# New orders of work within a tile for the third layer's attention and feed-forward stage

## Chip, cores and metric

One Trainium2 chip; the program runs on all 8 of its cores. The metric is the device time of the slowest core in microseconds. TensorE is called PE here, VectorE DVE, ScalarE ACT, GpSimd POOL and SyncE, which issues the DMAs, SP.

## The reference

Four gated layers, each `x = x + s * silu(ffn(layernorm(x)))`. The change lies in the third. Its s is a two-way Mamba block; its gate is a stack of six local-attention and feed-forward layers with the residual inside:

```python
for i in range(DEPTH):                       # 6
    x = attn_layer(shift_tokens(x), Wqkv[i], q_scale[i], k_scale[i], Wo[i]) + x
    x = ffn_layer(shift_tokens(x), ln_g[i], ln_b[i], W1[i], b1[i], W2[i], b2[i]) + x

# attn_layer: 16 heads of 64; q, k = l2norm(q)*qs, l2norm(k)*ks, then scaled rotary;
# attention over windows of 32 tokens and the window before; out @ Wo
# ffn_layer: layer norm, a, gate = split(xn @ W1 + b1); a * gelu(gate) @ W2 + b2
```

The scan of the Mamba block, which the same stage carries, is for each of 2 directions and 16 states

```python
hc = dA_t * hc + dBx_t
y  = einsum('bdn,bn->bd', hc, C_t)           # summed over the states
```

## The kernel before

`l2_ffn_stage` (line 1644) works on the 512 tokens of the core in tiles of 128: `TILES` = 4, `DEPTH` = 6, so `M` = 24 tiles, numbered m = 4 d + t. In each engine's block stand small functions, one for a step of tile m, and a function `slot(m)` that lists them with an offset each; `all_tiles` calls slot for m from -3 to M + 5. A step whose tile does not exist does nothing. An engine does its steps in exactly that order. Between engines, semaphores set the order, waited for inside each step. The slots are thus a software pipeline written out by hand: several tiles are in flight, and the same step name appears on different engines at different offsets.

The steps of tile m, in the order of the data:

- PE `turn_y` transposes the residual y; ACT `shift_copies` writes it as xsT, shifted by a token in one half. `turn_y(m)` waits until tile m - 3 has its final y.
- PE `project(m, k)` makes queries (0), keys (1) and values (2), in PSUM banks 0 and 1 for queries and values, 2 and 3 for keys. ACT `squares(m, k)`, DVE `norms(m, k)` (a reduction and a maximum), POOL `inverse_norms(m, k)` (a power), DVE `normalize(m, k)`, POOL `cosines(m, k)`, DVE `swap(m, k)` (two products over half heads) and `rotate(m, k)` (their sum) give rotated queries and keys. POOL `scaled_rotary` makes the rotary tables of the next depth once per depth, when the argument is tile t = 2.
- PE `turn_qk(m, k)` transposes them; ACT `copy_q`, `copy_k` copy them out, `copy_values` the values to `vt`, from where SP `move_values(m)` moves them by three DMAs to `vw`.
- Four quads i of heads and query blocks: PE `scores(m, i)`, DVE `maxima`, ACT `exps`, DVE `inverse_sums`, POOL `scale`, PE `turn`, DVE `copy_probs`, PE `pv`, ACT `copy_outputs`. All quads use PSUM bank 4 for the scores, 5 for the turned probabilities, 6 for the outputs, so scores of one quad wait for the exponentials of the one before.
- PE `mix` (output weights), DVE `mix_out` (adds y), PE `shift`, DVE `moments_of`, POOL `inverse_deviation`, DVE `normalize_shifted`, PE `turn_xn2`, ACT `affine`, PE `gates`, ACT `gelu` (with a table load on either side), PE `halves`, DVE `gate_hidden`, PE `feed`, POOL `add_bias`, DVE `feed_out`, which writes the tile's final y (line 2252) and counts `y_ready`.

The 32 scans are spread over the tiles: `scan_of(m, c)` gives a scan to j = 2 m + c unless j % 3 is 2. Each has ACT `decay`, DVE `scan_in`, `scan`, `scan_out`, POOL `scan_sum` (`add_up`). Its two rows of B and C are broadcast to all partitions by two DMAs, `spread_rows`, 256 KB each, into one of two buffers. `spread_rows(s + 2)` waits for `scan_out` of scan s.

SP's loop runs over m: move the values of tile m (waits for their copy); at t = 0 load the next depth's query and key weights, at t = 1 its other weights (into one of two slots: for depth d + 1 both wait until all four tiles of depth d - 1 have counted `y_ready`, in `free_slot`); then the rows of the scans that follow those of tile m - 1. SP waits in order, so a wait holds everything behind it.

## Time and profile before

| | before |
|---|---|
| median of 3 runs | 1295.86 us (1294.33 to 1296.59) |
| the profiled execution | 1293.75 us |
| its span on the slowest core | 1291.6 us |
| spans of the 8 cores | 1279.6 to 1291.6 us |
| busy, whole span | PE 78%, DVE 64%, ACT 53%, POOL 48% |
| granted PE clock, mean | 0.89 of full |

The changed stage begins near 424 us and ends near 1151 us on the slowest core. Busy time of an engine in a stretch is the sum of its instructions there; the timeline gives each instruction's start and duration, and in brackets how long its engine stood idle before it and what ended that. Instructions of an engine overlap by some 0.1 us, so starts and not ends are to be subtracted. PE clock is given as a share of full speed.

### The profile page before, as it was taken

The page shows a single profiled execution, that of the slowest core. Times are in us where ns is not written, and L with a number is a line of the kernel's source. Part 1 is how long each engine was busy: PE and PEld are TensorE (multiplying, and loading weights), DVE is VectorE, ACT ScalarE, POOL GpSimd, SP SyncE. Part 2 cuts the span into 40 slices and gives each one's busy share as a digit, 9 for nine tenths or more (in the row PEclk, how much of TensorE's full clock was granted, in tenths as well). Part 3 has the DMA queues.
Part 4 walks back from the last instruction along what each step waited for, and adds up shares of the span by engine and source line. Part 5 has one row for each costly group of instructions (what it writes and reads, how often), then busy time and mean ns, then how long its engine had stood idle before and what let it go on. Part 6 is the DMA issues. An engine that isn't in the chain of part 4 may idle for free. (4 is left out here: it accounts for less than half of the span.)

```text
span 1291.6 us, 22785 instructions; the slowest of 8 cores (1279.6 to 1291.6 us)
## 1 busy us (share of the span) xinstructions
PE 1004.6 (78%) x8091; PEld 705.0 (55%) x8091; DVE 829.4 (64%) x1566; ACT 687.2 (53%) x1843; POOL 615.2 (48%) x393
## 2 busy tenths in 40 slices
PE   3789994889973268888878888787888888744797
PEld 2456673356651136555656666565655666642575
DVE  2645552245543478888888889879868888633353
ACT  1555562367754045565665655565555556521475
POOL 1512231023321256877787687769657777411000
PEclk9799998789997588999898989989889989866798
DMA  4100000400001532224401621433063221105000
GB/s 130 68 1 2 2 1 2 138 2 1 2 1 33 140 108 42 50 70 102 114 28 39 168 58 38 98 88 78 2 143 82 54 58 42 42 17 168 6 1 5
DMA packets 36631, 71.76 MB, mean 56 GB/s; under 512 B 11152, under 2 KB 16552, under 8 KB 36520
## 3 DMA queue, kind: packets, MB, share of 16 engines
q1 hardware_dynamic: 36520, 70.31, 21.0%
q8 instruction: 66, 1.08, 0.4%
q14 instruction: 45, 0.37, 0.1%
HBM read 51.16 MB, written 1.05 MB: 40 GB/s over the span
## 5 line engine op out<-in xcount | busy, mean ns | idle before, releaser
L1859 POOL TENSOR_TENSOR l2f_rn<-l2f_ss,neghalf 128x16 f32<-128x16 f32 x48 | 157.3, 3277 | 119.7 <-DVE l2f_ss L2153 119.7
L2357 ACT ACTIVATE l2f_p<-ps,l2f_negmax 128x96 f32<-128x96 f32 x384 | 125.6, 341 | 98.1 <-DVE l2f_negmax L2190 95.3
L274 POOL TENSOR_TENSOR l_p<-l_p,l_rinv 128x256 f32<-128x256 f32 (+18 forms) x64 | 74.7, 1168 | 214.2 <-DVE l_rinv L268 214.2
L1976 PE MATMUL ps<-l2f_wqkv,l2f_xsT 128*128 128x512 f32 x288 | 150.2, 648 | 13.7 <-DMA l2f_wqkv<-L_ffn_Wqkv_dram 8.7
L64 ACT ACT_TABLE_LOAD x110 | 141.1, 1283 | 4.4 <-PEq L37 2.5
L2174 DVE TENSOR_TENSOR l2f_swp<-l2f_nrm,l2f_rot 128x512 f32<-128x512 f32 x96 | 142.8, 1526 | 0.2
L1866 POOL TENSOR_TENSOR l2f_cosd<-l2f_nrm,l2f_rot 128x1024 f32<-128x1024 f32 x48 | 133.5, 2783 | 15.2 <-DVE l2f_nrm L2161 15.2
L1909 POOL TENSOR_TENSOR l2f_p<-l2f_p,l2f_rinv 128x384 f32<-128x384 f32 x96 | 106.1, 1105 | 41.7 <-DVE l2f_rinv L2198 41.7
L261 ACT ACTIVATE l_p<-ps,l_negmax 128x128 f32<-128x128 f32 (+27 forms) x160 | 79.3, 501 | 57.2 <-DVE l_negmax L245 56.2
L2190 DVE TENSOR_REDUCE l2f_negmax<-ps 128x4 f32<-128x384 f32 x96 | 53.1, 553 | 73.7 <-PE ps L2009 73.7
L2020 PE MATMUL ps<-ident,l2f_p 128*96 128x128 f32 x384 | 68.2, 306 | 27.1 <-POOL l2f_p L1909 27.1
L1987 PE MATMUL ps<-ident,l2f_cosd 128*128 128x128 f32 x384 | 67.2, 333 | 27.2 <-DVE l2f_cosd L2183 27.2
L1976 PEld LDWEIGHTS ps<-l2f_wqkv,l2f_xsT 128*128 128x128 f32 x288 | 54.9, 212 | 59.8 <-issue 47.4
L2009 PE MATMUL ps<-l2f_kT,l2f_qT 64*64 64x96 f32 x1536 | 87.5, 255 | 0.0
L2009 PEld LDWEIGHTS ps<-l2f_kT,l2f_qT 64*64 64x64 f32 x1536 | 68.8, 137 | 29.8 <-issue 29.8
L2040 PEld LDWEIGHTS ps<-l2f_pT,l2f_vw 96*64 96x64 f32 x1536 | 55.9, 145 | 50.9 <-DVE l2f_pT L2207 20.1
L2040 PE MATMUL ps<-l2f_pT,l2f_vw 96*64 96x64 f32 x1536 | 69.6, 236 | 15.0 <-DMA l2f_vw<-l2f_vt 11.3
L2357 ACT ACTIVATION_READ_ACCUMULATOR l2f_p<-ps,l2f_negmax 128x1 f32 x384 | 78.8, 205 | 0.0
L245 DVE TENSOR_REDUCE l_negmax<-ps 128x2 f32<-128x256 f32 (+22 forms) x80 | 60.9, 762 | 24.9 <-PE ps L231 19.4
L1987 PEld LDWEIGHTS ps<-ident,l2f_cosd 128*128 128x128 f32 x384 | 58.2, 177 | 34.0 <-issue 32.1
L2151 DVE TENSOR_REDUCE l2f_ss<-l2f_cosd 128x16 f32<-128x1024 f32 x48 | 57.9, 1206 | 26.7 <-ACT l2f_cosd L2321 26.7
L2321 ACT ACTIVATE l2f_cosd<-ps 128x1024 f32<-128x1024 f32 x48 | 49.1, 1024 | 46.8 <-PE ps L1976 46.8
(259 smaller groups left out, 2224.2 us busy)
## 6 DMA issues: line engine op xcount, KB each, us to landing
mamba_rows<-mamba_low_rank SPq DMA_DIRECT2D x64, 256.0 KB, 5.9
l2f_wqkv<-L_ffn_Wqkv_dram SPq DMA_DIRECT2D x18, 512.0 KB, 6.7
l2f_vw<-l2f_vt SPq DMA_DIRECT2D x24, 384.0 KB, 6.7
l_w<-L_w_dram SPq DMA_DIRECT2D x10, 768.0 KB, 11.1
l2f_vw<-l2f_vt SPq DMA_DIRECT2D x24, 256.0 KB, 5.6
l2f_wo<-L_ffn_Wo_dram SPq DMA_DIRECT2D x6, 512.0 KB
l2f_vw<-l2f_vt SPq DMA_DIRECT2D x18, 128.0 KB, 5.3
l2f_w<-L_ffn_W_dram SPq DMA_DIRECT2D x6, 344.0 KB
```

Of the source, the lines that this page charges most:

```text
L64: self.nc.scalar.preload_act_table_set(name)
L261: ins = self.nc.scalar.activation(self.p[:, n % self.bufs, h, 0:nk], s[:, h], ACT.Exp, bias=self.negmax[:, n, h:h + 1], accum_out=self.row ...
L274: self.nc.gpsimd.tensor_tensor(self.p[:, n % self.bufs, :, 0:nk], self.p[:, n % self.bufs, :, 0:nk], self.rinv[:, n].unsqueeze(2).broadcas ...
L1859: nc.gpsimd.tensor_tensor(rn[:, k], ss[:, k], g.neghalf[:, 0:HEADS], ALU.pow).then_inc(rn_ready[k], 1)
L1866: nc.gpsimd.tensor_tensor(cosd[:, k].rearrange("p (h d) -> p h d", d=DH), nrm[:, k].rearrange("p (h d) -> p h d", d=DH), rot[:, d % 2, k, ...
L1909: nc.gpsimd.tensor_tensor(p[:, i % 2], p[:, i % 2], rinv[:, s, cols].unsqueeze(2).broadcast_to([P, QUAD, KW]), ALU.mult).then_inc(scaled, 1)
L1976: ins = nc.tensor.matmul(g.ps[:, 2 * (k % 2) + hf], xsT[:, WINDOW + t * P:WINDOW + (t + 1) * P], wqkv[:, d % SLOTS, k * HD + hf * 512:k * ...
L1987: ins = nc.tensor.transpose(g.ps[:, 2 * k + c // 4, (c % 4) * P:(c % 4 + 1) * P], cosd[:, k, c * P:(c + 1) * P], g.ident[:])
L2009: ins = nc.tensor.matmul(out[rows, c * KW:(c + 1) * KW], qT[rows, pair, t % 2, j * QB:(j + 1) * QB], kT[rows, pair, w * QB:w * QB + KW], s ...
L2040: ins = nc.tensor.matmul(g.ps[hf * DH:(hf + 1) * DH, 6, c * QB:(c + 1) * QB], vw[:, (QBS * t + j) % (2 * QBS), col:col + DH], pT[:, i % 2, ...
L2174: ch.done(nc.vector.tensor_tensor(heads(swp[:])[:, :, to:to + 32], heads(nrm[:, k])[:, :, frm:frm + 32], rot[:, d % 2, k, 1, t, to:to + 32 ...
L2357: ins = nc.scalar.activation(p[:, i % 2, c], g.ps[:, 4, c * KW:(c + 1) * KW], ACT.Exp, bias=negmax[:, s, col:col + 1], accum_out=rowsum[:, ...
```

## The change

Nothing is added or removed. In the slots of POOL, PE, DVE and ACT the same steps stand in another order, with other offsets: the slots of an engine are cut at another place, and the offsets between engines are shifted by a slot or two, which by itself changes nothing, since every engine runs through all slots in one go. What changes is the order in which the steps of neighbouring tiles follow each other. On SP the scan's rows stand ahead of the two weight loads.

Some of the differences, told by what stands next to what: scores(m, 0) now stands ahead of project(m + 1, 0) on PE, and mix(m - 1) ahead of turn_qk(m, 1); the four pv of a tile are done before the next tile's scores; on ACT exps(m, 0) stands ahead of squares(m + 1, 0); on DVE the scan of c = 0 follows mix_out and the one of c = 1 lies between maxima 1 and 2; on POOL scaled_rotary stands between inverse_deviation and add_bias in place of the end of the slot.

```diff
--- before.py
+++ after.py
@@ -1840,14 +1840,14 @@
             for m in range(M):
                 d, t = m // TILES, m % TILES
                 move_values(m)
+                for c in range(2):
+                    s = scan_of(m - 1, c)
+                    if s is not None and s + mb.ROWS < SCANS:
+                        mb.spread_rows(sp, s + mb.ROWS)
                 if t == 0 and d + 1 < DEPTH:
                     load_queries_keys(d + 1)
                 if t == 1 and d + 1 < DEPTH:
                     load_others(d + 1)
-                for c in range(2):
-                    s = scan_of(m - 1, c)
-                    if s is not None and s + mb.ROWS < SCANS:
-                        mb.spread_rows(sp, s + mb.ROWS)
 
         @block.gpsimd
         def _(pool):
@@ -1912,19 +1912,19 @@
 
 
             def slot(m):
-                scale(m - 5, 3)
-                inverse_norms(m - 3, 0)
-                scale(m - 4, 0)
-                inverse_norms(m - 3, 1)
-                inverse_deviation(m - 5)
-                cosines(m - 3, 0)
-                add_bias(m - 5)
-                scale(m - 4, 1)
-                cosines(m - 3, 1)
-                scale(m - 4, 2)
-                scan_sum(m - 6, 0)
-                scan_sum(m - 6, 1)
-                scaled_rotary(m - 4)
+                inverse_norms(m - 1, 1)
+                scale(m - 2, 3)
+                cosines(m - 1, 1)
+                scan_sum(m - 1, 0)
+                inverse_deviation(m - 2)
+                scaled_rotary(m)
+                add_bias(m - 2)
+                scale(m - 1, 0)
+                inverse_norms(m, 0)
+                scale(m - 1, 1)
+                scan_sum(m - 1, 1)
+                scale(m - 1, 2)
+                cosines(m, 0)
 
             def scan_sum(m, c):
                 scan_step(m, c, lambda s: mb.add_up(pool, s))
@@ -2100,30 +2100,30 @@
 
 
             def slot(m):
-                project(m + 1, 2)
+                scores(m - 1, 2)
+                turn(m - 1, 1)
+                pv(m - 1, 0)
+                scores(m - 1, 3)
+                turn(m - 1, 2)
+                halves(m - 2)
+                pv(m - 1, 1)
+                project(m, 2)
+                feed(m - 2)
+                pv(m - 1, 2)
+                turn(m - 1, 3)
+                turn_y(m + 1)
+                turn_qk(m, 0)
+                pv(m - 1, 3)
+                mix(m - 1)
+                turn_qk(m, 1)
+                shift(m - 1)
+                scores(m, 0)
+                project(m + 1, 0)
                 turn_xn2(m - 1)
-                pv(m, 0)
+                scores(m, 1)
                 gates(m - 1)
-                scores(m, 3)
-                turn(m, 1)
-                turn_qk(m + 1, 0)
-                halves(m - 1)
-                pv(m, 1)
-                feed(m - 1)
-                turn(m, 2)
-                turn_y(m + 2)
-                turn_qk(m + 1, 1)
-                project(m + 2, 0)
-                scores(m + 1, 0)
-                pv(m, 2)
-                turn(m, 3)
-                project(m + 2, 1)
-                pv(m, 3)
-                scores(m + 1, 1)
-                mix(m)
-                turn(m + 1, 0)
-                shift(m)
-                scores(m + 1, 2)
+                project(m + 1, 1)
+                turn(m, 0)
 
             all_tiles(slot)
 
@@ -2253,37 +2253,37 @@
 
 
             def slot(m):
-                inverse_sums(m, 0)
-                norms(m + 1, 1)
-                maxima(m, 1)
-                normalize(m + 1, 0)
+                inverse_sums(m - 1, 2)
+                copy_probs(m - 1, 1)
+                norms(m, 1)
+                maxima(m - 1, 3)
+                copy_probs(m - 1, 2)
+                swap(m, 0)
+                gate_hidden(m - 2)
+                inverse_sums(m - 1, 3)
+                rotate(m, 0)
+                normalize(m, 1)
+                feed_out(m - 2)
+                copy_probs(m - 1, 3)
+                swap(m, 1)
+                rotate(m, 1)
                 mix_out(m - 1)
-                copy_probs(m, 0)
-                moments_of(m - 1)
-                inverse_sums(m, 1)
-                maxima(m, 2)
-                normalize_shifted(m - 1)
-                swap(m + 1, 0)
-                normalize(m + 1, 1)
-                inverse_sums(m, 2)
-                rotate(m + 1, 0)
-                maxima(m, 3)
-                copy_probs(m, 1)
-                swap(m + 1, 1)
-                gate_hidden(m - 1)
-                rotate(m + 1, 1)
-                feed_out(m - 1)
-                inverse_sums(m, 3)
-                scan_in(m - 1, 1)
-                copy_probs(m, 2)
-                scan(m - 1, 1)
-                scan_in(m, 0)
-                scan_out(m - 1, 1)
-                maxima(m + 1, 0)
-                norms(m + 2, 0)
-                copy_probs(m, 3)
                 scan(m, 0)
                 scan_out(m, 0)
+                moments_of(m - 1)
+                scan_in(m, 1)
+                maxima(m, 0)
+                normalize_shifted(m - 1)
+                inverse_sums(m, 0)
+                norms(m + 1, 0)
+                maxima(m, 1)
+                scan(m, 1)
+                scan_out(m, 1)
+                inverse_sums(m, 1)
+                scan_in(m + 1, 0)
+                copy_probs(m, 0)
+                maxima(m, 2)
+                normalize(m + 1, 0)
 
             def scan_in(m, c):
                 scan_step(m, c, lambda s: mb.input_part(dve, nc.vector, s))
@@ -2391,24 +2391,24 @@
 
 
             def slot(m):
-                exps(m + 1, 1)
-                decay(m + 2, 0)
-                exps(m + 1, 2)
-                affine(m)
-                copy_values(m + 2)
-                copy_outputs(m + 1, 0)
-                gelu(m)
-                exps(m + 1, 3)
-                copy_q(m + 2)
-                shift_copies(m + 3)
-                copy_k(m + 2)
-                copy_outputs(m + 1, 1)
-                squares(m + 3, 0)
-                copy_outputs(m + 1, 2)
-                exps(m + 2, 0)
-                squares(m + 3, 1)
-                copy_outputs(m + 1, 3)
-                decay(m + 2, 1)
+                exps(m - 1, 1)
+                squares(m, 1)
+                exps(m - 1, 2)
+                gelu(m - 2)
+                copy_outputs(m - 1, 0)
+                exps(m - 1, 3)
+                copy_outputs(m - 1, 1)
+                copy_values(m)
+                copy_outputs(m - 1, 2)
+                copy_outputs(m - 1, 3)
+                shift_copies(m + 1)
+                copy_q(m)
+                decay(m, 1)
+                copy_k(m)
+                exps(m, 0)
+                squares(m + 1, 0)
+                affine(m - 1)
+                decay(m + 1, 0)
 
             def decay(m, c):
                 scan_step(m, c, lambda s: mb.decay(act, s))
```

## Rows read from the trace of the kernel before

**Rows 1.** Timeline, DVE: feed-forward results; start us, duration us, line, operation, out<-in.

```profile
540.61 0.29 DVE L2252 TENSOR_TENSOR gate<-ps,l2f_ymb 128x128 f32<-128x128 f32 x1
...
736.04 0.28 DVE L2252 TENSOR_TENSOR gate<-ps,l2f_ymb 128x128 f32<-128x128 f32 x1
...
763.55 0.29 DVE L2252 TENSOR_TENSOR gate<-ps,l2f_ymb 128x128 f32<-128x128 f32 x1 [0.32 <-PE ps L2097]
...
1050.27 0.29 DVE L2252 TENSOR_TENSOR gate<-ps,l2f_ymb 128x128 f32<-128x128 f32 x1 [0.32 <-PE ps L2097]
```

**Rows 2.** Windows, 540 to 1080 us: length, then busy time of each engine.

```profile
sum 540.00, PE 450.88 PEld 328.16 DVE 457.37 ACT 319.27 POOL 409.99; mean PE 90.18 PEld 65.63 DVE 91.47 ACT 63.85 POOL 82.00
```

**Rows 3.** List of waits, 540 to 1080 us: total us, times, longest.

```profile
DVE l2f_negmax L2190 <- PE ps L2009: 52.0, 41, 5.1
...
PE ps L2040 <- DMA l2f_vw<-l2f_vt: 11.3, 3, 5.0
```

**Rows 4.** Timeline, DVE, one tile: maxima, squares' sum, swap, rotation; idle before in brackets.

```profile
740.47 0.56 DVE L2190 TENSOR_REDUCE l2f_negmax<-ps 128x4 f32<-128x384 f32 x1 [2.90 <-PE ps L2009]
...
744.82 1.19 DVE L2151 TENSOR_REDUCE l2f_ss<-l2f_cosd 128x16 f32<-128x1024 f32 x1
...
758.03 3.00 DVE L2174 TENSOR_TENSOR l2f_swp<-l2f_nrm,l2f_rot 128x512 f32<-128x512 f32 x2
...
761.73 1.50 DVE L2183 TENSOR_TENSOR l2f_cosd<-l2f_cosd,l2f_swp 128x1024 f32<-128x1024 f32 x1
```

**Rows 5.** Timeline, PE: transposes, projection, scores, output products; last row at slow clock.

```profile
736.53 1.04 PE L1987 MATMUL ps<-ident,l2f_cosd 128*128 128x128 f32 x8
...
737.50 1.95 PE L1976 MATMUL ps<-l2f_wqkv,l2f_xsT 128*128 128x512 f32 x4
...
739.29 0.33 PE L2003 MATMUL ps<-l2f_band,identb 128*128 128x384 bf16 x1
...
739.55 0.88 PE L2009 MATMUL ps<-l2f_kT,l2f_qT 64*64 64x96 f32 x16
...
744.95 2.05 PE L2050 MATMUL ps<-l2f_wo,l2f_oT 128*128 128x128 f32 x16
...
764.37 1.91 PE L1987 MATMUL ps<-ident,l2f_cosd 128*128 128x128 f32 x8
```

**Rows 6.** Timeline, ACT: squares; first and last instruction of a quad of exponentials.

```profile
743.43 1.02 ACT L2321 ACTIVATE l2f_cosd<-ps 128x1024 f32<-128x1024 f32 x1 [0.61 <-PE ps L1976]
...
776.25 0.34 ACT L2357 ACTIVATE l2f_p<-ps,l2f_negmax 128x96 f32<-128x96 f32 x1 [2.03 <-DVE l2f_negmax L2190]
...
777.44 0.21 ACT L2357 ACTIVATION_READ_ACCUMULATOR l2f_p<-ps,l2f_negmax 128x1 f32 x1
```

**Rows 7.** Lines, POOL, 540 to 1080 us: count, busy us, mean ns, idle before.

```profile
L1859 POOL TENSOR_TENSOR l2f_rn<-l2f_ss,neghalf 128x16 f32<-128x16 f32 x38 | 125.6, 3304 | 88.1 <-DVE l2f_ss L2153 88.1
...
L1866 POOL TENSOR_TENSOR l2f_cosd<-l2f_nrm,l2f_rot 128x1024 f32<-128x1024 f32 x38 | 106.4, 2800 | 11.6 <-DVE l2f_nrm L2161 11.6
...
L1909 POOL TENSOR_TENSOR l2f_p<-l2f_p,l2f_rinv 128x384 f32<-128x384 f32 x77 | 84.8, 1102 | 25.0 <-DVE l2f_rinv L2198 25.0
...
L1409 POOL TENSOR_TENSOR mamba_ysum<-mamba_ysum,mamba_dBx 128x512 f32<-128x512 f32 x26 | 45.2, 1740 | 1.0
...
L1885 POOL TENSOR_TENSOR l2f_rot<-l2f_rope,l2f_qks 128x128 f32<-128x128 f32 x20 | 14.1, 719 | 0.0
...
L1882 POOL TENSOR_TENSOR l2f_rot<-l2f_rope,l2f_qks 128x256 f32<-128x256 f32 x10 | 13.2, 1321 | 0.0
```

**Rows 8.** Timeline, DVE, first tile of the stage: both swap products.

```profile
450.04 1.30 DVE L2174 TENSOR_TENSOR l2f_swp<-l2f_nrm,l2f_rot 128x512 f32<-128x512 f32 x2
```

**Rows 9.** DMA issues, 540 to 1080 us, scan rows: KB each, us to landing.

```profile
mamba_rows<-mamba_low_rank SPq DMA_DIRECT2D x52, 256.0 KB, 5.8
```

**Rows 10.** Windows of 1 us: busy us by engine, PE clock granted, DMA.

```profile
756.00:757.00 1.00, 0.09 (x1) 0.00 (x0) 1.00 (x2) 0.98 (x2) 1.00 (x1) 1.00 0.00 0
...
758.00:759.00 1.00, 1.00 (x7) 1.00 (x6) 1.00 (x2) 1.00 (x7) 1.00 (x1) 0.50 0.00 0
```

## Prediction

> **What bounds the kernel now.** I read the page's engine shares first, then looked for the stretch in which the changed function runs. It is the six-deep attention and feed-forward stage, 24 tiles of 128 tokens. The row of the feed-forward result (the last step of a tile, line 2252) gives its rhythm: from 540.61 to 1050.27 us lie 18 tiles, so 28.3 us each [rows 1]. Nearly half the span is this stage. In the windows over 540 to 1080 us PE is busy 450.9 and DVE 457.4 of 540 us, ACT 319 and POOL 410 [rows 2]: 23.9 us of a 28.3 us tile for DVE. So no engine is full, and the tile's length is DVE's work plus 4.3 us of waiting. The list of waits says for what: DVE waits 52 us for scores on PE [rows 3], 2.7 us per tile, and the timeline shows the place, ahead of the first maxima after line 2252 [rows 4]. That is the path rotation of the keys, transposes, copy of the keys, scores, maxima. The four quads of scores share one PSUM bank, so maxima, exponentials and the next scores follow each other strictly.
>
> Every engine takes its instructions in the written order here. A new order thus changes no busy time but what is late when another engine needs it. I therefore walk one tile through the old order and through the new, with the same durations, and take the difference; what the walk leaves out is then left out of both.
>
> **Durations used.** On PE at full clock: eight query or key transposes 1.04, a projection 1.95, a quad of scores 0.33 and 0.88 (1.14 together), eight output products 2.05 [rows 5]. On ACT: a quad of exponentials from 776.25 to 777.65, 1.4, and a 1024-column square or copy 1.02 [rows 6]. On DVE: maxima 0.56, squares' sum 1.19 with 0.17 behind it, so 1.4, the two swap products 3.0, a rotation 1.5 [rows 4], less 0.1 where the next one starts early. On POOL: inverse norms 3.3, cosines 2.8, a scaling 1.1, a scan sum 1.7, and the scaled rotary tables 2 of 1.32 and 4 of 0.72, 5.5 us a depth [rows 7]. A hand-over between engines costs about 0.1.
>
> **The old order, walked.** From the feed-forward result at 0: turn_y and key transposes to 1.5, project(0) to 3.4, scores(0) to 4.5 with the key copy hidden under the projection, maxima at 4.55 (the trace has 4.43, [rows 1, 4]). Then sums, scan and normalization at DVE's pace to the third maxima at 14.1, both swaps and rotations at DVE's pace to 26.4. The walk gives 26.4; a tile at good clock takes 27.5, the mean 28.3 [rows 1]. So the walk is 1.9 short: clock stretches, below, and small waits. I add the same 1.9 to the new walk.
>
> **The new order, walked.** I set the end of rotate(m, 1) at 0. Key transposes end at 1.2 and the key copy at 2.3. PE has only shift(m-1) to do meanwhile, since project(m+1, 0) now stands behind scores(m, 0): scores at 2.4, maxima at 3.6. Under this DVE has mix_out, the scan, scan_out, moments and scan_in of the next scan, 3.2 us: the wait of 2.9 that the old order has here shrinks to 0.4. That is the gain of the reordering. But behind maxima(m, 0) stand normalize_shifted, inverse_sums(m, 0) and norms(m+1, 0). The inverse sums need the exponentials (to 5.6), and norms need squares(m+1, 0), which ACT does only behind those exponentials (to 6.6). DVE waits 0.8 and 0.9 there. In the old order the squares came ahead of the exponentials. At 8.0 norms are done, so the rotation's end to there costs 8.0 us, of which DVE works 5.4: the wait was moved, not removed.
>
> From 8.0 on, two chains run beside each other. DVE: maxima(m, 1), scan, scan_out, inverse_sums, scan_in, copy_probs, maxima(m, 2) at 11.6, normalize(m+1, 0) to 13.2, norms, maxima and two copies to 16.8, swap(m+1, 0). POOL: inverse_norms 3.3 (more beside a scan), scale(m, 1), scan_sum, scale(m, 2), cosines(m+1, 0), inverse_norms(m+1, 1): 3.3 + 1.1 + 1.7 + 1.1 + 2.8 + 3.3 = 13.3, so the second norms are ready at 21.4. DVE would be at normalize(m+1, 1) at 21.9 with a swap of 3.0. From there normalize, feed_out, copy_probs(m, 3), swap and rotate take 1.1 + 0.2 + 0.6 + 3.0 + 1.4 = 6.3. Sum 28.2.
>
> One term is smaller in the new order. The first two swaps of the stage ran in 1.30 while POOL did something else, against 3.00 in the steady part [rows 4, 8]; the list of lines has 1.54 as the mean of one, so the steady ones are nearly all slow. Where cosines or scalings of POOL run beside a swap, it takes more than twice as long. In the new order the first swap meets the end of cosines(m+1, 0) and then inverse_norms, which moves only 16 columns. Between 1.3 and 3.0 I take 2.1, as about half of it is covered, which brings 0.9; the second swap still runs beside cosines(m+1, 1). 28.2 - 0.9 = 27.3, and POOL's chain allows no less than about 27.2. The difference to the old walk is +0.9 us per tile, with bounds of -1.3 (both swaps free of POOL) and +1.8 (none). Counting 21 tiles (24 less the filling and draining ones): +19 us, from -27 to +38.
>
> The Trainium skill bears on this term (GPSIMD Engine Reference, the table ahead of Terminology): POOL's SBUF interfaces are shared with DVE, with contention when DVE has two SBUF inputs. The swap, rotate and scans are such instructions. Rows 4 and 8 agree for the swap. By this rule alone the order that keeps them apart would be the faster one, and this is the first rival below.
>
> **Scaled rotary.** It moves from the end of POOL's slot to a place ahead of add_bias and scale(m, 0). Before, it lay in POOL's idle time (POOL waits for sums [rows 7]) and cost nothing. Now its 5.5 us run from about 4.3 to 9.8, so scale(m, 0) ends near 11.5 in place of 7, and inverse_norms(m+1, 0) near 14.5 in place of 11.3. Normalize(m+1, 0) is then 2.5 late, and POOL's chain behind it 3. I take 2.6, five times: +13 (0 if the slack of the chain takes it up, +17 at most).
>
> **SP's order.** Scans now run one tile earlier against the loads, so their rows must too, and they stand ahead of the weights. Three times PE waited for value moves, 11.3 us in all [rows 3]; at a depth change these are issued behind the weights and up to four row loads. The tile intervals show about 5 us of that in the end. With the rows out of the way I take it as gained: -5 (0 to -11). On the other side, at t = 1 the rows for scan (m+1, 1) are issued behind a wait for y_ready, 1 MB of weights and three value moves: about 5 us after feed_out, and a row takes 5.8 to land [rows 9], so 11 or more, while scan_in wants it 8 us after feed_out. This meets tiles 9 and 13 alone, as the others have no scan there or no wait. 3 us twice, half of it beside the rotary's delay: +3 (0 to +12).
>
> **Sum.** +19 + 13 - 5 + 3 = +30 us. The profiled execution took 1293.75 us (span 1291.6); the median of the runs is 1295.9, and 1295.9 + 30 gives 1326.
>
> **Rivals.** (a) **Contention and clock relieved**, faster. PE's clock is granted at 0.50 in a good part of the old tiles, after PE stood nearly idle around 756 us [rows 10]; there the key transposes take 1.91 in place of 1.04 [rows 5, 10], on the path to the scores. The late tile then shows 28.6 in place of 27.5. If the new order spreads PE's waits so that the clock stays at its higher level (2.4 GHz in place of 1.2), that gives back up to 1.0 per tile, and if both swaps are mostly free of POOL another 1 beyond my 0.9. With the rest unchanged: 30 - 42 = -12, and where the rotary is hidden too, -20: about 1280. For it: the wait of 2.9 is really covered. Against: in my walk PE still waits at feed(m-2) and again at turn(m-1, 3) and at mix. 0.28.
>
> (b) **The slow clock lands on mix**, still slower. Mix(m-1) now stands ahead of turn_qk(m, 1) on PE. If the clock falls after the waits around feed, the eight output products take near 4 us in place of 2.05, and the key transposes, the scores and DVE behind them start 2 to 3 us later. In half of the tiles that is 1.2 us each, 26 us: 1352, and up to 1370. It decides from the point where mix ends later than rotate(m, 1); at full clock it ends 0.5 before. 0.14.
>
> (c) **Nothing moves**: the chain of tiles (turn_y needs the result of the tile three before) gives the same period whatever the order. DVE's idle time is then 4.3 per tile as before, and the time 1294 to 1298. 0.08.
>
> **How the numbers follow.** Forecast 0.50, 1305 to 1345; (a) 0.28; (b) 0.14; (c) 0.08. The range leaves out the far end of (a) and the far end of (b): 1277 to 1353. Less than 0.2% (2.6 us) is about what a measurement of this kernel can't tell from no change. Faster by more: 0.29, from (a) and a little of (c). Within it: 0.08. Slower: 0.63, from the forecast, (b) and some of (c).
>
> **What would show it.** In the profile after: the tile interval on the feed-forward result near 29.2 us; DVE's wait for scores ahead of the first maxima below 1 us, and in its place waits for exponentials and for squares ahead of the inverse sums and of norms, together near 1.7; the first swap of a tile well under 3.0; turn(m, 0) late in tiles 1, 5, 9, 13 and 17, with POOL in the rotary; no wait of PE for values at a depth change. The forecast is wrong if DVE's idle time per tile falls under 4 us, or if the swaps shrink by more than 2 us per tile; (b) is right if mix at 0.50 is found ahead of late key transposes.

## Result and the profile after

The changed kernel is slower, by little: 1306.43 us median (20 runs) against 1294.28 of the kernel before in 20 runs, ratio 1.007 with a 95% interval of 1.0041 to 1.01, so 5 to 13 us. Some runs of either kernel have a die at a lower clock; they are left out of every ratio here. The forecast was +30 us. The direction was right and the size was not, and the terms of the sum were further off than their total.

The profiled execution took 1312.73 us. The page's first line:

```profile
span 1310.6 us, 22785 instructions; the slowest of 8 cores (1279.1 to 1310.6 us)
```

Windows, the answer to [rows 2] (length, busy time by engine, granted PE clock), one stretch and the sum:

```profile
760.00:870.00 110.00, 86.34 (x793) 57.97 (x793) 84.44 (x138) 63.97 (x195) 68.82 (x50) 0.95 0.24 66
...
sum 540.00, PE 432.44 PEld 297.37 DVE 423.64 ACT 308.98 POOL 330.20; mean PE 86.49 PEld 59.47 DVE 84.73 ACT 61.80 POOL 66.04
```

The same stretch of the kernel before:

```profile
760.00:870.00 110.00, 93.15 (x856) 67.49 (x854) 91.31 (x144) 63.40 (x191) 81.18 (x51) 0.90 0.31 78
```

DVE is busy 424 us where it was 457, POOL 330 where it was 410, and PE's clock is 0.95 in the stretch where it was 0.90: instructions got shorter that nobody changed. The lines show which. After (count, busy us, mean ns, idle before):

```profile
L1859 POOL TENSOR_TENSOR l2f_rn<-l2f_ss,neghalf 128x16 f32<-128x16 f32 x37 | 107.7, 2911 | 27.4 <-DVE l2f_ss L2153 27.4
...
L1866 POOL TENSOR_TENSOR l2f_cosd<-l2f_nrm,l2f_rot 128x1024 f32<-128x1024 f32 x37 | 87.0, 2352 | 11.2 <-DVE l2f_nrm L2161 11.2
...
L2174 DVE TENSOR_TENSOR l2f_swp<-l2f_nrm,l2f_rot 128x512 f32<-128x512 f32 x76 | 76.5, 1045 | 0.0
```

Before, the swap products:

```profile
L2174 DVE TENSOR_TENSOR l2f_swp<-l2f_nrm,l2f_rot 128x512 f32<-128x512 f32 x76 | 114.2, 1542 | 0.0
```

One swap product takes 1.05 us in place of 1.54, cosines 2.35 in place of 2.80, inverse norms 2.91 in place of 3.30 [rows 7]. Part of what the lines of the kernel before book as their work was contention: one engine held up while the other ran.

The rhythm of the tiles answers to [rows 1]. After, slowest core:

```profile
544.15 0.28 DVE L2252 TENSOR_TENSOR gate<-ps,l2f_ymb 128x128 f32<-128x128 f32 x1
...
716.19 0.28 DVE L2252 TENSOR_TENSOR gate<-ps,l2f_ymb 128x128 f32<-128x128 f32 x1
...
752.51 0.27 DVE L2252 TENSOR_TENSOR gate<-ps,l2f_ymb 128x128 f32<-128x128 f32 x1
...
779.76 0.28 DVE L2252 TENSOR_TENSOR gate<-ps,l2f_ymb 128x128 f32<-128x128 f32 x1
...
806.74 0.28 DVE L2252 TENSOR_TENSOR gate<-ps,l2f_ymb 128x128 f32<-128x128 f32 x1
...
833.91 0.28 DVE L2252 TENSOR_TENSOR gate<-ps,l2f_ymb 128x128 f32<-128x128 f32 x1
...
871.67 0.28 DVE L2252 TENSOR_TENSOR gate<-ps,l2f_ymb 128x128 f32<-128x128 f32 x1
...
1072.63 0.27 DVE L2252 TENSOR_TENSOR gate<-ps,l2f_ymb 128x128 f32<-128x128 f32 x1
```

Plain tiles take 27.0 to 27.3, below the mean of 28.3 before. But 716.19 to 752.51 is 36.3 and 833.91 to 871.67 is 37.8. The 18 tiles from 544.15 to 1072.63 take 528.5 us; before, they took 509.7 [rows 1]. On core 0, which has fewer other waits, from the second tile to the twentieth (before, then after):

```profile
538.41 0.28 DVE L2252 TENSOR_TENSOR gate<-ps,l2f_ymb 128x128 f32<-128x128 f32 x1
...
1041.74 0.29 DVE L2252 TENSOR_TENSOR gate<-ps,l2f_ymb 128x128 f32<-128x128 f32 x1 [0.32 <-PE ps L2097]
```

```profile
532.50 0.27 DVE L2252 TENSOR_TENSOR gate<-ps,l2f_ymb 128x128 f32<-128x128 f32 x1
...
1043.27 0.27 DVE L2252 TENSOR_TENSOR gate<-ps,l2f_ymb 128x128 f32<-128x128 f32 x1
```

That is 503.3 us before and 510.8 after. Three tiles there have 36.3, 37.3 and 29.5; the other fifteen take 27.2 on average. So the change gains 0.8 us in a plain tile of this core, and three tiles are together 22 us longer than plain ones. The loss differs by core: 19 us in these 18 tiles on the slowest core, 7 on core 0. On core 0 the whole span does not grow (1279.1 us after, 1279.6 before), since its first result comes 4.8 us earlier.

The waits of DVE say what the long tiles wait for (list of waits, 540 to 1080 us, slowest core):

```profile
DVE mamba_dBx L1385 <- DMA mamba_rows<-mamba_low_rank: 36.2, 12, 9.1
DVE l2f_rinv L2198 <- ACT l2f_p L2357: 35.3, 42, 1.5
...
DVE l2f_ss L2151 <- ACT l2f_cosd L2321: 15.2, 18, 0.9
...
POOL l2f_rot L1882 <- DMA l2f_wqkv<-L_ffn_Wqkv_dram: 10.2, 4, 4.3
...
DVE l2f_negmax L2190 <- PE ps L2009: 7.8, 15, 1.1
```

The first row is the late scan rows. The second and third are DVE's waits for exponentials and for squares; before, they were 0.2 and 9.4. The fourth is the rotary's, waiting for weights. The last answers to [rows 3]: 7.8 us of waiting for scores where 52 were. PE's wait for value moves, 11.3 before, is gone. The timeline has the place of one of the long waits:

```profile
731.42 0.69 DVE L1385 TENSOR_TENSOR mamba_dBx<-mamba_rows,mamba_dtx 128x512 f32<-128x512 f32 x1 [7.57 <-DMA mamba_rows<-mamba_low_rank]
```

and SP's timeline tells why the rows are late:

```profile
716.49 0.33 SPq L1809 DMA_DIRECT2D l2f_qks<-L_ffn_q_scale_dram  x1
...
717.36 0.89 SPq L1811 DMA_DIRECT2D l2f_wqkv<-L_ffn_Wqkv_dram  x2
...
720.71 1.54 SPq L1366 DMA_DIRECT2D mamba_rows<-mamba_low_rank  x2
```

SP stands in the wait for `y_ready` until 716.5. Only then come the weights, the value moves and, at 720.7, the rows, which land at 731.4, behind some 1.8 MB. DVE wanted them at 723.8.

A plain tile of the changed kernel, DVE, the answer to [rows 4]:

```profile
772.98 1.50 DVE L2153 TENSOR_SCALAR l2f_ss<-l2f_ss 128x16 f32<-128x16 f32 x1
...
775.46 1.28 DVE L2174 TENSOR_TENSOR l2f_swp<-l2f_nrm,l2f_rot 128x512 f32<-128x512 f32 x2
...
780.74 2.75 DVE L2174 TENSOR_TENSOR l2f_swp<-l2f_nrm,l2f_rot 128x512 f32<-128x512 f32 x2
...
788.28 0.56 DVE L2190 TENSOR_REDUCE l2f_negmax<-ps 128x4 f32<-128x384 f32 x1 [0.86 <-PE ps L2009]
...
790.30 0.18 DVE L2198 RECIPROCAL l2f_rinv<-l2f_rowsum 128x4 f32<-128x4 f32 x1 [1.13 <-ACT l2f_p L2357]
...
791.38 1.22 DVE L2151 TENSOR_REDUCE l2f_ss<-l2f_cosd 128x16 f32<-128x1024 f32 x1 [0.89 <-ACT l2f_cosd L2321]
...
794.73 0.18 DVE L2198 RECIPROCAL l2f_rinv<-l2f_rowsum 128x4 f32<-128x4 f32 x1 [1.47 <-ACT l2f_p L2357]
```

The first swap of the tile takes 1.28, the second, beside cosines, 2.75. Three waits are those that the walk had: for scores 0.86 (0.4 in the walk), for exponentials 1.13 (0.8), for squares 0.89 (0.9). The last line is a wait that the walk did not have: where no scan stands behind the second maxima, DVE waits 1.47 for the next exponentials. The first line is the small maximum behind the squares' sum. It takes 1.50 in place of 0.17, and does so once in nearly every tile; the part on the swap below comes back to it.

### The profile page after: what moved, and what is told of

Same layout as the page of the kernel before. It is cut to its first block and busy times, and to the rows that moved or that the text cites. A ratio compares the mean times of both kernels' runs of the same rounds, so it can differ in the third digit from the quotient of the medians.

```text
span 1310.6 us, 22785 instructions; the slowest of 8 cores (1279.1 to 1310.6 us)
## 1 busy us (share of the span) xinstructions
PE 1001.3 (76%) x8091; PEld 679.9 (52%) x8091; DVE 806.4 (62%) x1566; ACT 688.3 (53%) x1843; POOL 541.9 (41%) x393
## 3 DMA queue, kind: packets, MB, share of 16 engines
HBM read 51.16 MB, written 1.05 MB: 40 GB/s over the span
## 5 line engine op out<-in xcount | busy, mean ns | idle before, releaser
L1859 POOL TENSOR_TENSOR l2f_rn<-l2f_ss,neghalf 128x16 f32<-128x16 f32 x48 | 140.1, 2919 | 40.6 <-DVE l2f_ss L2153 40.5
L1909 POOL TENSOR_TENSOR l2f_p<-l2f_p,l2f_rinv 128x384 f32<-128x384 f32 x96 | 99.4, 1035 | 99.6 <-DVE l2f_rinv L2198 96.7
L1866 POOL TENSOR_TENSOR l2f_cosd<-l2f_nrm,l2f_rot 128x1024 f32<-128x1024 f32 x48 | 113.4, 2362 | 19.3 <-DVE l2f_nrm L2161 19.3
L2174 DVE TENSOR_TENSOR l2f_swp<-l2f_nrm,l2f_rot 128x512 f32<-128x512 f32 x96 | 97.4, 1053 | 0.1
L2020 PE MATMUL ps<-ident,l2f_p 128*96 128x128 f32 x384 | 63.1, 289 | 27.7 <-POOL l2f_p L1909 24.5
L2371 ACT COPY l2f_oT<-ps 128x256 f32<-128x256 f32 x96 | 35.9, 373 | 89.1 <-PE ps L2040 88.9
L2207 DVE COPY l2f_pT<-ps 96x512 f32<-96x512 f32 x96 | 65.0, 677 | 11.0 <-PE ps L2020 8.6
L1409 POOL TENSOR_TENSOR mamba_ysum<-mamba_ysum,mamba_dBx 128x512 f32<-128x512 f32 x32 | 41.0, 1280 | 72.0 <-DVE mamba_dBx L1401 72.0
L2020 PEld LDWEIGHTS ps<-ident,l2f_p 128*96 128x96 f32 x384 | 41.0, 130 | 53.0 <-POOL l2f_p L1909 35.8
L301 PE MATMUL ps<-ident,l_p 128*128 128x128 f32 x406 | 63.9, 283 | 0.6 <-POOL l_p L274 0.6
```

Source lines behind the costliest of these rows:

```text
L1859: nc.gpsimd.tensor_tensor(rn[:, k], ss[:, k], g.neghalf[:, 0:HEADS], ALU.pow).then_inc(rn_ready[k], 1)
L1866: nc.gpsimd.tensor_tensor(cosd[:, k].rearrange("p (h d) -> p h d", d=DH), nrm[:, k].rearrange("p (h d) -> p h d", d=DH), rot[:, d % 2, k, ...
L1909: nc.gpsimd.tensor_tensor(p[:, i % 2], p[:, i % 2], rinv[:, s, cols].unsqueeze(2).broadcast_to([P, QUAD, KW]), ALU.mult).then_inc(scaled, 1)
L2020: ins = nc.tensor.transpose(g.ps[0:KW, 5, c * P:(c + 1) * P], p[:, i % 2, c], g.ident[:])
L2174: ch.done(nc.vector.tensor_tensor(heads(swp[:])[:, :, to:to + 32], heads(nrm[:, k])[:, :, frm:frm + 32], rot[:, d % 2, k, 1, t, to:to + 32 ...
```

## The experiments

**Weights a tile later.** Undoes what holds SP at t = 0.

```diff
-                if t == 0 and d + 1 < DEPTH:
+                if t == 1 and d + 1 < DEPTH:
                     load_queries_keys(d + 1)
-                if t == 1 and d + 1 < DEPTH:
+                if t == 2 and d + 1 < DEPTH:
                     load_others(d + 1)
...
-                if m % TILES != 2 or not 0 <= d < DEPTH:
+                if m % TILES != 3 or not 0 <= d < DEPTH:
```

> The changed kernel with both weight loads of the next depth one tile later (t = 1 and t = 2, still behind the scan's rows), so that the value moves and rows of tile t = 1 no longer stand behind a wait for y_ready; the scaled rotary follows by a tile, as it needs those weights. Theory (the new order itself is faster than the old, and what it loses is DVE waiting for late scan rows, 36 us in the changed kernel from 540 to 1080 us): that wait falls under 15 us, no tile takes over 32 us, most take 27.0 to 27.5, and the kernel takes 1270 to 1280, 0.98 to 0.99 of before. Rival (the new order is no faster in itself, and other waits take the place of the rows): 1290 to 1305, with tiles near 28.

Measured: 1285.55 us, ratio 0.9899 (0.986 to 0.9937). The tiles of 36 and more are gone, plain tiles take 27.0 to 27.4. But the longest tile takes 33.4, where none over 32 was expected, and rows are still late by a little on the profiled core:

```profile
DVE mamba_dBx L1385 <- DMA mamba_rows<-mamba_low_rank: 22.3, 13, 3.9
```

22.3 us, where under 15 was expected; the time lies above the range of 1270 to 1280. On cores 4 to 7 of the same execution this wait is at most 1.5 us and the 18 tiles take 27.2 us on average. So the theory's direction holds, and so does the plain tile, but the blocked SP was not the only cause of late rows.

**Rotary a tile later, alone.** Only the last of the edits above.

> The changed kernel with the scaled rotary of the next depth one tile later (t = 3 in place of 2 in POOL's slot), everything else as it is. Theory (late rows are the loss; the rotary lies in the time in which DVE waits for them, or costs only the excess of tiles without a row wait): tiles 9 and 13's wait stays at 36 to 38 us, two or three of the 29.8 to 30.8 us tiles get 1 to 3 us shorter, so 3 to 8 us less than the changed kernel, 1.00 of before. Rival (my forecast's term, 2.6 us for each of five depths): 13 us less, 0.995 of before.

Measured: 1300.2 us, ratio 1.004 (1.0011 to 1.007), against 1.007 of the changed kernel: 4 us less, and the two intervals overlap. The profiled core has 37.1 and 37.5 in the two long tiles, 29.8 in one, and 27.0 to 27.5 in all the other steady ones, so the other tiles of 28 to 31 us that the changed kernel has on this core went. That is not shown to be the rotary's doing: in the changed kernel cores 0 to 3 hardly have such tiles, and in this run cores 0 and 1 have some (28.1 to 29.2). Its wait for rows:

```profile
DVE mamba_dBx L1385 <- DMA mamba_rows<-mamba_low_rank: 19.7, 3, 8.6
```

Whether the rotary costs 0 or 8 us the runs don't settle. The 13 of the forecast isn't supported.

**The scan's rows first, in the kernel before.** SP's part of the change alone:

```diff
                 move_values(m)
+                for c in range(2):
+                    s = scan_of(m - 1, c)
+                    if s is not None and s + mb.ROWS < SCANS:
+                        mb.spread_rows(sp, s + mb.ROWS)
                 if t == 0 and d + 1 < DEPTH:
...
-                for c in range(2):
-                    s = scan_of(m - 1, c)
-                    if s is not None and s + mb.ROWS < SCANS:
-                        mb.spread_rows(sp, s + mb.ROWS)
```

> The kernel before with SP's part of the change alone: the scan's rows ahead of the weight loads. Theory (at a depth change PE's wait for value moves, 11.3 us in three places, came from rows issued behind the weights and ahead of the values): that wait falls to under 4 us, the kernel gets 3 to 8 us faster, 0.994 to 0.998 of before. Rival (the values wait for the y_ready wait and for the weights' bytes, whatever the rows do): no difference within 0.2%, PE still waits 8 us or more for values.

Measured: 1302.57 us, ratio 1.0072 (1.0039 to 1.0106), slower. PE's wait for values grew, against the theory, and on seven of the eight cores (slowest core):

```profile
PE ps L2040 <- DMA l2f_vw<-l2f_vt: 18.6, 7, 4.8
```

In the old order a tile's last scan ends late, so rows that wait for it now hold the weights, and behind these the next value moves. The waits of SP agree: 385 us for the scans ahead of its rows where 296 were, and 18 for `y_ready` where 117 were. In the changed kernel SP does not wait for scans at all, as the new DVE order ends them a tile earlier. What the new order would do with SP's old order was not run. The term of -5 us for SP's order was thus wrong as a term of its own.

**More work for PE, in the kernel before.** Repeats write the same values.

```diff
+                for _ in range(2 if i == 1 else 1):
                     for c in range(QUAD):
                         ins = nc.tensor.transpose(g.ps[0:KW, 5, c * P:(c + 1) * P], p[:, i % 2, c], g.ident[:])
...
+                    hidden(m, 0)
                     hidden(m, 0).then_inc(halves_ready, 1)
```

> The kernel before with work added on PE where it waits: turn(m, 1) makes its four transposes twice and halves(m) its three products twice (the same values over themselves), 1.3 us more work per tile just ahead of the places where it waits for the rotation and for the gated hidden. Theory (the granted clock falls because PE stands idle there, and the old tile of 28.3 against 26.6 to 27.1 at full clock is that): granted clock over 540 to 1080 us rises from 0.91 to 0.96 or more, tiles near 27.3 to 27.8, the kernel 5 to 20 us faster in spite of more work. Rival (the clock does not hang on these places, or the slow stretches lie off the path): clock unchanged, kernel 0 to 20 us slower.

Measured: 1286.7 us, ratio 0.9962 (0.9925 to 0.9998). Faster with more work:

```profile
760.00:870.00 110.00, 93.38 (x926) 67.76 (x926) 95.36 (x149) 67.32 (x202) 86.37 (x52) 0.98 0.32 78
```

The clock is 0.98 in the stretch that had 0.90, and the mean over the whole span is 0.91 to 0.92 on all eight cores where it was 0.88 to 0.89. Half of the tiles take 27.1 to 27.4. Over the 18 tiles the mean is 27.3 to 27.4 on four cores and up to 27.9 on the others; before, it was 28.0 on six cores. So part of the old tile's length was the clock, some 0.6 us. The kernel as a whole gains 5 us, the lower end of what was expected, with an interval that ends just below no change. The run also corrects the walk: at this clock the old order takes 27.3, not the 26.4 that I had walked. The walk was 0.9 short, with small waits that the old order's trace has and I had left out (0.2 to 0.4 each).

**Cosines behind the second inverse norms, in the changed kernel.**

```diff
                 inverse_norms(m - 1, 1)
+                cosines(m - 1, 0)
                 scale(m - 2, 3)
...
                 scale(m - 1, 2)
-                cosines(m, 0)
```

> The changed kernel with POOL's cosines(m, 0) moved from ahead of inverse_norms(m, 1) to behind it, so that they run beside DVE's swap(m, 0). Theory (a swap takes 1.28 alone and 2.7 to 3.0 beside cosines): the first swap of a tile goes from 1.28 to about 2.7 or more, the tile from 27.2 to 28.5 to 30, since the rotation must also wait for the cosines; the kernel takes 1325 to 1365. Rival (the swap's length is a matter of clock or of the tile's place, not of POOL): the swap stays at 1.28, and only the wait for the cosines is added, 1 us a tile.

Measured: 1382 us, ratio 1.0658 (1.0593 to 1.0723), slower than either expected. It does not test the swap, since the swap was over before the cosines began; DVE, then POOL:

```profile
701.70 1.28 DVE L2174 TENSOR_TENSOR l2f_swp<-l2f_nrm,l2f_rot 128x512 f32<-128x512 f32 x2
...
706.19 1.76 DVE L2183 TENSOR_TENSOR l2f_cosd<-l2f_cosd,l2f_swp 128x1024 f32<-128x1024 f32 x1 [2.35 <-POOL l2f_cosd L1866]
...
716.92 0.29 DVE L2214 TENSOR_TENSOR l2f_ym<-gate,ps 128x128 f32<-128x128 f32 x1 [2.40 <-PE ps L2050]
```

```profile
703.74 2.35 POOL L1866 TENSOR_TENSOR l2f_cosd<-l2f_nrm,l2f_rot 128x1024 f32<-128x1024 f32 x1
```

But it shows rival (b) of the prediction. DVE waits 2.40 us for the output products, which take

```profile
713.10 3.78 PE L2050 MATMUL ps<-l2f_wo,l2f_oT 128*128 128x128 f32 x16 [0.53 <-ACT l2f_oT L2371]
```

3.78 in place of 2.05 [rows 5], at a clock of

```profile
714.00:715.00 1.00, 1.00 (x7) 1.00 (x7) 0.52 (x1) 0.53 (x1) 0.00 (x0) 0.50 0.00 0
```

0.50 (the seventh column), the lower of its two levels. Over 540 to 1080 us DVE waits 37.8 us for the cosines and 30.1 for the output products, some 2 us of each in a tile; the changed kernel has neither wait. The clock falls to 0.87 over the stage, and most tiles take 29.5 to 32.4 us. That the longer tile is what lowers the clock is argued from this one trace and not tested by itself. What is shown is the price: a slow mix holds DVE up by about 2 us a tile, near the 2 to 3 that (b) had for a slow tile. At the changed kernel's pace it does not start: mix has 281 ns per matmul there and 282 before.

**Projection and squares put back ahead.** Of the changed kernel:

```diff
-                scores(m, 0)
                 project(m + 1, 0)
+                scores(m, 0)
...
-                exps(m, 0)
                 squares(m + 1, 0)
+                exps(m, 0)
```

> The changed kernel with two neighbours put back as before: project(m + 1, 0) ahead of scores(m, 0) on PE, squares(m + 1, 0) ahead of exps(m, 0) on ACT. Theory (my walk: the wait ahead of the first maxima, the one for exponentials and the one for squares trade against each other): the wait for scores grows from 0.9 to 1.9 us, the wait for squares (0.9) goes, the exponentials end later, and the tile stays within 0.5 us of 27.2, the kernel within 1% of the changed one. Rival (the new places of these two steps are what makes the plain tile short): the tile goes to 28.5 or more, the kernel to 1335 or more.

Measured: 1310.7 us, ratio 1.0119 (1.0062 to 1.0176). Plain tiles take 27.5, 0.3 more. The waits trade as walked; that for squares is gone, and that for scores went from 7.8 to

```profile
DVE l2f_negmax L2190 <- PE ps L2009: 23.8, 30, 1.9
```

So in this case the walk gave a difference of a few tenths rightly, between two orders that are nearly the same. Only four executions were timed.

**A third buffer for the rows**, in the changed kernel: `DECAYS, ROWS = 3, 3`.

> The changed kernel with three buffers for the scan's rows in place of two (ROWS = 3), so each scan's rows are asked for one scan earlier; SP's order and the rotary stay as in the changed kernel. Theory (late rows cost the two long tiles, 9 and 13, and the small waits): DVE's wait for rows falls from 20 to 46 us to under 8 us, the tiles of 36 to 38 us go to 28 to 31 (what is left there is the rotary, which waits for its weights), the kernel takes 1272 to 1284, 0.983 to 0.992 of before. Rival (in these tiles it is the weights' bytes that hold everything, rows or not): the tiles stay over 33 us and the time over 1295.

Measured: 1288.82 us, ratio 0.992 (0.9879 to 0.9961). Over 540 to 1080 us DVE of the profiled core has no wait for rows left. The two long tiles take 29.7 and 31.4, the others at a depth change 29.3 and 30.0. There the rotary still waits for its weights:

```profile
POOL l2f_rot L1882 <- DMA l2f_wqkv<-L_ffn_Wqkv_dram: 10.2, 4, 3.7
```

This is the clean test of the rows: nothing but the time at which they may be loaded was changed. It is worth 1.5% against the changed kernel, 19 us; the time lies 5 us above the range of 1272 to 1284. It also bounds what late rows explain: without them the two long tiles are still 2.5 and 4.2 us longer than plain ones.

**Rows ahead of the value moves**, on top of the weights a tile later:

```diff
+                for c in range(2):
+                    s = scan_of(m - 1, c)
+                    if s is not None and s + mb.ROWS < SCANS:
+                        mb.spread_rows(sp, s + mb.ROWS)
                 move_values(m)
-                for c in range(2):
-                    s = scan_of(m - 1, c)
-                    if s is not None and s + mb.ROWS < SCANS:
-                        mb.spread_rows(sp, s + mb.ROWS)
```

> The kernel with both weight loads one tile later (the run loads later) and, besides, the scan's rows ahead of the value moves of the same tile, so that they no longer wait for the copy of the values, about 10 us earlier in each tile. Theory (all that is left over a plain tile of 27.2 are rows that land late, 14 to 27 us on the cores of one die): DVE's wait for rows falls under 3 us on all cores, every tile from the fourth on takes 26.9 to 27.6, and the kernel takes 1258 to 1268, 0.975 of before. Rival (the transfers are bound by what memory gives, and what is taken from the rows comes back as late values or weights): PE waits for values or weights by 8 us or more, and the time stays at 1275 to 1286.

Measured: 1275.02 us, ratio 0.9813 (0.9752 to 0.9874); 0.975 was expected and lies at the edge, the time itself 7 us above. Only five executions were timed. The stage does nearly what was said: every steady tile of every core takes 27.0 to 27.5, and from 540 to 1080 us no core waits for rows; ahead of that some wait once, up to 4.2 us, where under 3 was expected:

```profile
787.83 0.28 DVE L2252 TENSOR_TENSOR gate<-ps,l2f_ymb 128x128 f32<-128x128 f32 x1
...
842.29 0.27 DVE L2252 TENSOR_TENSOR gate<-ps,l2f_ymb 128x128 f32<-128x128 f32 x1
```

two tiles in 54.5 us, at full clock:

```profile
760.00:870.00 110.00, 91.83 (x883) 62.98 (x879) 92.27 (x150) 67.44 (x202) 73.11 (x53) 1.00 0.34 80
```

It beats both kernels. The new order together with this order of the loads takes 24 us less than before by the ratio (16 to 32), so the changed kernel gave back more than that to late transfers, 33 us. How much of the 24 the order within the tile brings, and how much the loads, is open: the old order was not run with these loads, only with the rows first, where it lost.

**Cosines ahead of the second inverse norms, in the kernel before.**

```diff
                 scale(m - 4, 0)
-                inverse_norms(m - 3, 1)
-                inverse_deviation(m - 5)
                 cosines(m - 3, 0)
+                inverse_deviation(m - 5)
+                inverse_norms(m - 3, 1)
```

> The kernel before with one swap of neighbours on POOL: cosines(m, 0) ahead of inverse_norms(m, 1) (the inverse deviation between them, as it was due), so that they are over when DVE begins swap(m, 0). Theory (beside POOL's cosines a swap takes 3.0 to 3.3, alone 1.3): the first swap of a tile falls to 1.3 to 2.0, the mean of one product from 1.54 to 1.1 to 1.3, tiles get 0.7 to 1.5 us shorter, 15 to 30 us in all, 0.977 to 0.989 of before. Rival (the swaps are hidden behind the norms' chain on POOL, which is as long as before): swaps get shorter, DVE waits for the norms instead, and the time changes by less than 0.5%.

Measured: 1292.72 us, ratio 0.9987 (0.9961 to 1.0012), no difference. DVE:

```profile
756.23 1.28 DVE L2174 TENSOR_TENSOR l2f_swp<-l2f_nrm,l2f_rot 128x512 f32<-128x512 f32 x2
...
758.78 1.23 DVE L2161 TENSOR_TENSOR l2f_nrm<-ps,l2f_rn 128x1024 f32<-128x1024 f32 x1 [1.26 <-POOL l2f_rn L1859]
```

The first swap of a tile takes 1.28, where it took 2.9 to 3.3, with nothing changed but what POOL does beside it: that is contention, shown. And the next line pays it back, 1.26 us of waiting for the second norms. The rival was right about the time, and the 15 to 30 us of the theory did not come.

**A scan in DVE's gap**, on top of the rows ahead:

```diff
                 normalize_shifted(m - 1)
+                scan(m, 1)
+                scan_out(m, 1)
                 inverse_sums(m, 0)
                 norms(m + 1, 0)
                 maxima(m, 1)
-                scan(m, 1)
-                scan_out(m, 1)
```

> The run with rows ahead of the value moves and, on DVE, scan(m, 1) and scan_out(m, 1) put ahead of inverse_sums(m, 0), into the time in which DVE waits for exponentials and squares (1.1 and 0.9 us). Theory (in my walk maxima(m, 2) is set by PE's chain at the same time, so DVE's saving is lost): tiles with this scan get 0.2 us shorter, the others none, 0 to 4 us in all. Rival (DVE's work is the bound from there on): these tiles, two of three, get 1.0 to 1.8 us shorter, 14 to 25 us in all, about 1255.

Measured: 1275.85 us, ratio 0.9852 (0.9796 to 0.9908), the same as without. Most tiles take 26.97 or 27.15, but two take 28.2, and the mean of the 18 is 27.2 as before. DVE waits elsewhere, 43.2 us here for exponentials where 37.4 were without this edit:

```profile
DVE l2f_rinv L2198 <- ACT l2f_p L2357: 43.2, 45, 1.5
```

That fits the walk, in which PE's chain to the third scores sets the time here; the chain itself was not varied.

**Both cures in the kernel before**: the busy PE and the early cosines.

> The kernel before with both of its own cures: the repeated transposes and products that keep PE at work, and cosines(m, 0) ahead of inverse_norms(m, 1). Theory (the old order is held by the clock; the shorter swap is paid back by DVE's wait for the second norms): tiles of 27.0 to 27.3, 0 to 5 us less than the run with the busy PE, 1280 to 1287. Rival (the two add, once the clock is up the swap's 1.7 us count): tiles near 26, 1255 to 1268.

Measured: 1288.76 us, ratio 0.9924 (0.9888 to 0.996), the busy PE alone 0.9962; the intervals overlap, and the time is 2 us above the range. Most tiles take 26.3 to 27.9, the mean of the 18 is 27.3 to 27.7 by core, and the wait for the second norms stays:

```profile
DVE l2f_nrm L2163 <- POOL l2f_rn L1859: 26.2, 31, 1.3
```

So the two don't add up to the rival's 1255 to 1268.

## Why the prediction was off, step by step

**The walk of the new order** gave 27.3 us for a tile, and plain tiles take 27.0 to 27.3. Up to the norms it is right to 0.1: in the traced tile from 757.4 us on, maxima come at 3.6 and norms are done at 8.0. Behind that, errors cancel, and the agreement is in part luck. The first swap begins at 18.0 and not at 16.8, as the small maximum takes 1.50; the swap then takes 1.28 and not 2.1; the norms on POOL are ready at 20.1 and not at 21.4. The claim that the wait for scores is moved and not removed holds: DVE waits 44 us less for scores, 35 more for exponentials and 6 more for squares.

**The surcharge of 1.9 us was the step that failed first.** The walk of the old order was 1.9 below its mean, and I carried this over to the new. The busy-PE run takes it apart. About 0.9 was missing in my walk of the old order alone. Some 0.6 was PE's slow clock. The rest, up to 0.4, belongs to the profiled core, whose mean of 28.3 against 28.0 on six others holds one tile of 32.0. The new order met little of this: its clock is 0.95 to 0.97 in every window in place of 0.89 to 0.94. So a plain tile changed by -0.8 (core 0) to -1.1 us and not by +0.9: some -20 us where the sum has +19. Rival (a) named the clock, with 0.28. On core 0 the mean of the old order is 28.0 and falls to 27.3 with the busy PE; a plain tile of the new order takes 27.2. So most of what the new order gains in a plain tile can be had by the clock alone, without moving a wait.

**Late rows were the term that was mis-sized most.** I had the place and the tiles right (9 and 13, no others; the long intervals stand at the results of tiles 8 and 12, which are written in the slots in which DVE waits), and priced them at 3 us twice, halved: +3. The waits themselves are 7.6 and 9.1 us, and the two tiles are 9 and 11 us longer than plain ones. The run with three buffers takes the rows' waits away and is 19 us faster than the changed kernel. I took 5.8 us from issue to landing out of a median [rows 9]; behind weights and values it is 10.7, from 720.71 to 731.42. And the prediction halved the term. The two tiles hold something else too, as the run with three buffers leaves 2.5 and 4.2 us of their excess. Besides, some ten smaller waits appear on the slowest core (36.2 us with the two large ones, against 17.5 on core 0), since rows wait for the value copy in every tile; the run with the rows ahead removes them.

**The rotary** was put at 13 us. Its six instructions take 3.2 us per depth when no DVE product runs beside them, in place of the 5.5 that I read from the list, where they stood in contention:

```profile
726.29 0.72 POOL L1882 TENSOR_TENSOR l2f_rot<-l2f_rope,l2f_qks 128x256 f32<-128x256 f32 x1 [1.20 <-DMA l2f_wqkv<-L_ffn_Wqkv_dram]
...
726.97 0.86 POOL L1885 TENSOR_TENSOR l2f_rot<-l2f_rope,l2f_qks 128x128 f32<-128x128 f32 x2
```

Moving it brought 4 us, within the intervals; whether it is what delays two to four tiles by 1 to 3 us on the slow cores is open.

**SP's order** at -5: PE's wait for values did go, but the rows' place alone does not do it, as the run with the rows first shows. That the new order of the scans is what it needs is argued from SP's waits.

**The swap's contention** was right as a mechanism. The first swap is at 1.28, below my 2.1. But what it frees is not used up by the chain of norms on POOL, as the prediction had it: from 540 to 1080 us DVE waits for norms once on core 0, 0.7 us, and not at all on core 4. The contention moved to another instruction. POOL, then DVE, in another tile:

```profile
744.84 2.35 POOL L1866 TENSOR_TENSOR l2f_cosd<-l2f_nrm,l2f_rot 128x1024 f32<-128x1024 f32 x1
747.37 2.91 POOL L1859 TENSOR_TENSOR l2f_rn<-l2f_ss,neghalf 128x16 f32<-128x16 f32 x1 [0.17 <-DVE l2f_ss L2153]
```

```profile
745.72 1.50 DVE L2153 TENSOR_SCALAR l2f_ss<-l2f_ss 128x16 f32<-128x16 f32 x1
```

DVE's small maximum begins at 745.72, beside the cosines, and ends when they do, at 747.2. Before, it took 0.17, and at most 0.43. So 1.3 us a tile are lost here of the 2.0 that the first swap gains. The swap that follows, 748.20 to 749.48, lies wholly beside an inverse norm of POOL (747.37 to 750.28) and is not lengthened by it: 1.28, as in all 19 such places of the stretch. The Trainium skill (GPSIMD Engine Reference, the table ahead of Terminology) has POOL's SBUF interfaces shared with DVE, with contention for DVE instructions with two SBUF inputs or in a 2-port mode. By the first half of that rule the swap grows beside cosines and the normalization, which reads PSUM, doesn't: the traces have 1.28 against 3.0 for the one, and 1.21 to 1.23 in both kernels for the other. The maximum has one tensor input; whether it runs in such a mode no run here shows.

Added up for core 0 with what was measured: 18 tiles at -0.8 are -14 us, the two tiles with late rows +19 and one tile +2: +7, which is the 510.8 against 503.3 above. The forecast's +30 had the wrong sign in its largest term, and its term for late rows was a sixth of what they cost; the two made up for each other in part. That the direction came out right is luck: with -20 in place of the +19 the same sum gives -9.

## What to carry to other kernels

When two orders are walked, the gap between walk and trace in the old one is not a constant to be added to the new one: find what it is made of first, since a part can be clock or contention that the order itself makes. When a step is moved ahead in a software pipeline, look at every transfer that it needs and at what the issuing queue waits for ahead of it; a load that is issued just in time is priced with the queue full and not by its median. And a queue that waits for a late event should have nothing behind it that is needed sooner.

## What was unexpected of the hardware

The kernel became faster with more work on PE: matmuls repeated where PE waits, four transposes and three products per tile, raised the clock from 0.90 to 0.98 in a stretch, shortened the query and key transposes from 329 to 287 ns each, and took 0.4% off the kernel (0.02 to 0.75%). And contention goes both ways: a pair of swap products takes 1.28 us alone and 2.7 to 3.4 beside POOL's cosines, these take 2.35 alone and up to 3.27, a scaling 0.83 against 1.27 and a scan sum 1.27 against 1.71. It also meets the smallest instructions: 16 columns took 1.50 us in place of 0.17 beside the cosines, while the swap beside an inverse norm took no more than alone.
